# One transformer layer with top-2 experts on one core: shared down product and last output projection in fp32, residual kept feature-major, the last head's list reordered

**Profile.** How to read it: one execution, slowest core, us unless ns; L and a number is a source line. 1 busy time by engine, 2 the same in 40 slices (tenths; PEclk the granted TensorE clock), 3 DMA queues, 4 the chain that set the end, 5 groups by cost and what they waited for, 6 DMA issues and landing times. The chain is left out here.

```text
span 992.4 us, 25979 instructions
## 1 busy us (share of the span) xinstructions
PE 924.8 (93%) x10330; PEld 776.1 (78%) x10330; DVE 740.9 (75%) x1775; ACT 713.3 (72%) x891; POOL 729.9 (74%) x460
## 2 busy tenths in 40 slices
PE   7889999999999999999999999999999787779992
PEld 5458888888888888888888888888887575669992
DVE  4978797878878786978797868778784667756664
ACT  4048888888888888788888888898889752335661
POOL 1328888888898888888989888898889845064442
PEclk8879999999999999999999999999999978879996
DMA  3321434343544444535414040404032015111214
GB/s 104 85 64 23 94 77 118 78 109 78 118 88 99 98 112 104 124 84 122 105 39 111 31 110 25 117 25 102 6 83 99 39 69 192 31 44 52 58 56 135
DMA packets 70103, 82.03 MB, mean 83 GB/s; under 512 B 8784, under 2 KB 53970, under 8 KB 67936
## 3 DMA queue, kind: packets, MB, share of 16 engines
q1 hardware_dynamic: 67712, 76.14, 31.1%
q0 software_dynamic: 2272, 4.24, 1.2%
HBM read 21.81 MB, written 25.30 MB: 47 GB/s over the span
## 5 line engine op out<-in xcount | busy, mean ns | idle before, releaser
L583 POOL TENSOR_TENSOR p_lo<-prob,p_hi 128x1024 f16<-128x1024 f32 x320 | 617.5, 1947 | 136.9 <-ACT p_hi L685 135.7
L684 ACT ACTIVATE prob<-st,p_bias 128x1024 f32<-128x1024 f32 x320 | 329.7, 1030 | 124.4 <-PE st L1276 98.0
L685 ACT ACTIVATE p_hi<-st,p_bias 128x1024 f16<-128x1024 f32 x320 | 327.7, 1024 | 0.0
L979 DVE TENSOR_REDUCE row_max<-bg 128x1 f32<-128x512 f32 x384 | 255.4, 685 | 14.6 <-PE bg L1201 9.1
L1275 PE MATMUL st<-big 128*128 128x512 f32 (+3 forms) x640 | 242.8, 382 | 3.0 <-ACT p_hi L685 1.7
L1201 PE MATMUL bg<-big 128*128 128x512 f32 (+3 forms) x640 | 236.5, 400 | 4.5 <-DVE v_parts L969 2.1
L1307 PE MATMUL pv<-v_parts,p_hi 128*128 128x65 f16 x2176 | 235.9, 194 | 1.8 <-POOL p_lo L583 1.8
L1307 PEld LDWEIGHTS pv<-v_parts,p_hi 128*128 128x128 f16 x2176 | 200.5, 96 | 45.5 <-issue 32.6
L1309 PE MATMUL pv<-v_parts,p_hi 128*128 128x64 f16 x2176 | 234.6, 195 | 0.0
L1276 PE MATMUL st<-big 65*128 65x512 f32 (+3 forms) x640 | 233.2, 370 | 0.0
L1311 PE MATMUL pv<-v_parts,p_lo 128*128 128x65 f16 x2176 | 233.0, 192 | 0.0
(11 more groups left out here) (224 smaller groups left out, 1227.9 us busy)
## 6 DMA issues: line engine op xcount, KB each, us to landing
big<-big SPq DMA_DIRECT2D x192, 128.0 KB, 2.3
row_dram<-fill SPq DMA_DIRECT2D x8, 1300.0 KB, 9.4
big<-part_dram SPq DMA_DIRECT2D x8, 1088.0 KB, 7.8
big<-big SPq DMA_DIRECT2D x16, 512.0 KB, 4.3
part_dram<-stage_parts SPq DMA_DIRECT2D x32, 176.0 KB, 3.2
part_dram<-stage_parts SPq DMA_DIRECT2D x16, 192.0 KB, 3.8
stage_raw<-ffn_w SPq DMA_DIRECT2D x16, 176.0 KB, 3.0
v_parts<-row_dram SPq DMA_DIRECT2D x39, 65.0 KB, 1.8
```

Of the source, the lines that this page charges most:

```text
L583: nc.gpsimd.tensor_tensor(o, a, b, ALU.subtract).then_inc(p_lo_ready, 1)
L684: nc.scalar.activation(o32, src, ACT.Exp, bias=p_bias[:], scale=D ** -0.5)
L685: nc.scalar.activation(o16, src, ACT.Exp, bias=p_bias[:], scale=D ** -0.5).then_inc(exp_done, 1)
L979: nc.vector.tensor_reduce(row_max[:, t, c:c + 1], bank, AX_X, ALU.max).then_inc(bg_drained, 1)
```

**Starting point.**

- median of 3 runs: 994.2 us (993.31 to 994.36)
- profiled execution, its own time: 994.17 us
- its span in the trace: 992.4 us
- busy: PE, DVE, ACT, POOL: 924.8, 740.9, 713.3, 729.9 us
- granted TensorE clock over the span: 0.957 of full speed

**Computes.**

```python
def attn(x):                       # x: 1 x 2048 x 128, 16 heads of 64
    q, k, v = split(einsum('bse,ehd->bshd', x, qkv_w) + qkv_b)
    p = softmax(where(tril, q k^T / 8, -big))
    return einsum('bqhd,hde->bqe', p v, out_w) + out_b
def ffn(x):                        # 8 experts and a shared one, hidden 352
    shared = (silu(x @ sg.T) * (x @ su.T)) @ sd.T
    topw, topi = top_k(softmax(x @ gate_w.T), 2); topw /= topw.sum()
    return shared + sum over the two chosen experts of topw * expert(x)
x = x + attn(layernorm(x))
x = x + ffn(layernorm(x))
```

**Patch.** The shared expert's down product is one fp32 product in place of a three-part one, so `h` is no longer split (`hidden_hi` and `hidden_lo` go). The same holds for the last head pair's output projection. The shared output is added to the residual before it is transposed (`base_sum`), and `turn` no longer writes the residual back. The inverse deviation of the first two blocks is computed for each block in its `turn` task, with scratch in a PSUM bank. The router chooses by logits; its exponentials and weights are computed after the tiles, and the weights are applied when the results are added. The list constants and `chosen` are bf16. Task lists, ring sizes (`HRING` 3, `XRING` 12) and the chunks of the way back (8) change.

```diff
-HRING, SRING = 2, 2
+HRING, SRING = 3, 2
-XRING, YRING, AHEAD = 8, 12, 2
+XRING, YRING, AHEAD = 12, 12, 2
...
-LAST_HEAD = {6: [("att_t", PAIRS - 1, 0)], 7: [("att_y", PAIRS - 1, 0)], 8: [("turn", 0)],
-             9: [("att_t", PAIRS - 1, 1)], 10: [("att_y", PAIRS - 1, 1)], 11: [("turn", 1)],
-             13: [("rows_t", 0)], 15: [("rows_t", 1)], 16: [("att_t", PAIRS - 1, 2), ("logits", 0)],
-             17: [("att_y", PAIRS - 1, 2)]}
+LAST_HEAD = {5: [("att_t", PAIRS - 1, 0)], 6: [("att_y", PAIRS - 1, 0)], 7: [("turn", 0)],
+             9: [("att_t", PAIRS - 1, 1), ("rows_t", 0)], 10: [("att_y", PAIRS - 1, 1)], 11: [("turn", 1)],
+             13: [("rows_t", 1)], 15: [("att_t", PAIRS - 1, 2)], 16: [("logits", 0)], 17: [("att_y", PAIRS - 1, 2)],
+             18: [("ranks", 0)], 19: [("turn", 2)]}
... (VectorE)
+            def inverse_deviation(t0, n, scratch):
+                t = slice(t0, t0 + n)
+                aside = [newton[:, 2 + k, 0:n] if scratch is None else scratch[:, 8 * k:8 * k + n] for k in range(3)]
+                variance, halved, copy = aside
+                own(nc.vector.tensor_scalar(variance, mean_var[:, t, 1], EPS, None, ALU.add))
...
+                for k, constant in enumerate(RSQRT_STEPS):
+                    other = y
+                    if scratch is not None:
+                        other = copy
+                        own(nc.vector.tensor_copy(copy, y))
+                    own(nc.vector.tensor_tensor(square, other, y, ALU.mult))
+                    own(nc.vector.tensor_tensor(square, square, var_half[:, 0:n], ALU.mult))
...
                 elif task[0] == "turn":
...
-                    nc.vector.tensor_copy(res[:, blk(b)], bank).then_inc(bg_drained, 1)
...
+                    if b < 2:
+                        att = ("att_y", PAIRS - 1, b)
+                        inverse_deviation(4 * b, 4, bg[:, NUMBER[att] % BGRING]).then_inc(bg_drained, 1)
+                        dve.wait_ge(bg_drained, drained(att))
+                        rows_of(attn, bank, b).then_inc(bg_drained, 1)
+                    elif b == 2:
+                        nc.vector.tensor_copy(x_rows, bank).then_inc(bg_drained, 1)
+                    else:
+                        dve.wait_ge(bg_drained, drained(("turn", 2)))
+                        own(inverse_deviation(8, 8, None))
+                        rows_of(attn, x_rows, 2).then_inc(ln_rows, 1)
+                        rows_of(attn, bank, 3).then_inc(bg_drained, 1)
...
-            def hidden_lo(q):
-                dve.wait_ge(h_hi_ready, q + 1)
-                wait(dve, down_done, q - HRING + 1)
-                nc.vector.tensor_tensor(h_lo[q % HRING], h32[q % HRING], h_hi[q % HRING], ALU.subtract
-                                        ).then_inc(h_lo_ready, 1)
...
+            def base_sum(b):
+                dve.wait_ge(down_done, FC * (b + 1))
+                nc.vector.tensor_tensor(res[:, blk(b)], res[:, blk(b)], pv[:, :], ALU.add).then_inc(shared_summed, 1)
... (VectorE, in the loop over tiles)
+                if i == 2:
+                    table(EARLY, TILES - EARLY)
+                if i == 3:
+                    top_differences()
+            router_weights()
+            rows = res[:, :].rearrange("p (t d) -> p t d", d=P)
+            for c in range(CHUNKS):
+                dve.wait_ge(y_landed[c], 16)
+                for r in range(2):
+                    for t in range(NT)[chunk(c)]:
+                        last = nc.vector.scalar_tensor_tensor(out=rows[:, t], in0=y_rows[:, t, r, :], scalar=top_w[:, t, r:r + 1],
+                                                              in1=rows[:, t], op0=ALU.mult, op1=ALU.add)
... (TensorE)
+                    if i == PAIRS - 1:
+                        nc.tensor.matmul(bank, wo_all[:, i, :], att_whole, start=True, stop=True).then_inc(bg_ready, 1)
+                        return
...
             def down(q):
-                pe.wait_ge(h_lo_ready, q + 1)
+                pe.wait_ge(h_ready, q + 1)
...
-                mm3(pv[:, :], shared_hi[:, d], shared_lo[:, d], h_hi[q % HRING], h_lo[q % HRING],
-                    c == 0, c == FC - 1).then_inc(down_done, 1)
+                nc.tensor.matmul(pv[:, :], shared_down[:, c * P:(c + 1) * P], h32[q % HRING], start=(c == 0),
+                                 stop=(c == FC - 1)).then_inc(down_done, 1)
...
+            gate_up_shared(0)
+            background_task(("att_t", PAIRS - 1, 3))
+            gate_up_shared(1)
+            background_task(("att_y", PAIRS - 1, 3))
+            gate_up_shared(2)
+            background_task(("turn", 3))
+            down(0)
+            gate_up_shared(3)
+            down(1)
+            gate_up_shared(4)
+            down(2)
+            gate_up_shared(5)
+            background_task(("rows_t", 2))
+            background_task(("rows_t", 3))
+            down(3)
+            down(4)
+            background_task(("logits", 1))
+            down(5)
+            gate_up_shared(6)
+            gate_up_shared(7)
+            background_task(("ranks", 1))
... (steps 8 to 11 with base 0 to 3 follow)
```

More of the change, by code:

```diff
@@ L49 @@
 FILLS = 8
+CHUNKS = 8
 V_SLOTS = ((8, 13), (5, 12))
@@ L134 @@
 PROLOGUE += [("v", 0, q) for q in range(4)] + max_tasks(0) + [("shift", 0)]
-TAIL = [("ranks", 0), ("att_t", PAIRS - 1, 3), ("att_y", PAIRS - 1, 3), ("turn", 2), ("turn", 3), ("rows_t", 2),
-        ("rows_t", 3), ("base", 0), ("logits", 1), ("base", 1), ("ranks", 1), ("base", 2), ("base", 3)]
+TAIL = [("att_t", PAIRS - 1, 3), ("att_y", PAIRS - 1, 3), ("turn", 3), ("rows_t", 2), ("rows_t", 3), ("logits", 1),
+        ("ranks", 1), ("base", 0), ("base", 1), ("base", 2), ("base", 3)]
 STAGED = [(e, j) for e in range(EXPERTS) for j in range(3)]
@@ L269, in layer_kernel @@
         up_terms = wr_flat[0][:, 32:96].rearrange("p (e f) -> p e f", e=EXPERTS)
[L270 to L277, removed]
+        sums = wr_flat[0][:, 96:96 + 2 * DUMP].rearrange("p (k i) -> p k i", k=2)
+        step = wr_flat[0][:, 192:200]
+        taken = wr_flat[0][:, 208:217]
+        first_row = wr_flat[0][:, 224:225]
+        count = [wr_flat[0][:, 240 + 8 * g:248 + 8 * g] for g in range(2)]
         silu = [pflat[:, k * BLK:(k + 1) * BLK] for k in range(SRING)]
         h32 = [pflat[:, (SRING + k) * BLK:(SRING + k + 1) * BLK] for k in range(HRING)]
-        h_hi = [split_flat[:, k * BLK:(k + 1) * BLK] for k in range(HRING)]
-        h_lo = [stage_parts[:, k * BLK:(k + 1) * BLK] for k in range(HRING)]
         tail = pflat[:, (SRING + HRING) * BLK:]
@@ L390, in tiles_of, with rows_done, chunk @@
             return slice(8 * g, 8 * g + 8)
+        def rows_done(eng, b):
+            if b == 2:
+                eng.wait_ge(ln_rows, 1)
+            else:
+                eng.wait_ge(bg_drained, drained(("turn", b)))
+        def chunk(c):
+            return slice(c * NT // CHUNKS, (c + 1) * NT // CHUNKS)
         block = ctx.enter_context(nc.Block())
@@ L482, in _ @@
             sp.wait_ge(st_ready, H * NG)
-            for e in range(3, 7):
+            for e in range(3, EXPERTS):
                 expert_weights(e)
-            sp.wait_ge(bg_ready, drained(("att_y", PAIRS - 1, 3)))
-            expert_weights(7)
             for i in range(TILES):
@@ L599, in _ @@
                         split_pair_weights(i + 1)
-                    if n == SPLIT_SLOT and s == 1 and i + 1 < PAIRS:
+                    if n == SPLIT_SLOT and s == 1 and i + 1 < PAIRS - 1:
                         split_out_weights(i + 1)
@@ L606, in scatter_rows @@
                 pool.wait_ge(places_ready, g + 1)
[L607 to L610, removed]
+                pool.wait_ge(ids_ready, 2)
+                rows_done(pool, 2 * g)
+                rows_done(pool, 2 * g + 1)
+                for r in range(2):
+                    if r:
+                        pool.wait_ge(second_ready, 2 * (g + 1))
+                    for t in range(8 * g, 8 * g + 8):
                         nc.gpsimd.indirect_dma_start(
                             out=row_dram[:, :], out_offset=bass.IndirectOffsetOnAxis(ap=place_u[:, r, t:t + 1], axis=0),
-                            in_=source, in_offset=None, bounds_check=CAP_ROWS - 1, oob_is_err=False
-                            ).then_inc(x_scattered[g], 16)
+                            in_=second[:, t, :] if r else attn[:, t, :], in_offset=None,
+                            bounds_check=CAP_ROWS - 1, oob_is_err=False).then_inc(x_scattered[g], 16)
             def scatter_y(i):
@@ L624, in _ @@
             pool.wait_ge(filled, 16 * FILLS)
-            for g in range(2):
-                scatter_rows(g)
+            scatter_rows(0)
+            scatter_rows(1)
             for i in range(TILES):
@@ L662, in stage_high, with router_exps @@
                 nc.scalar.copy(stage_hi[:, 0:w], stage_raw[:, 0:w]).then_inc(stage_hi_ready, 1)
-            def router_exps(g):
-                act.wait_ge(bg_drained, drained(("logits", g)))
```

(216 more changed lines are left out.)

275 lines of the change are left out of this document (102 added, 173 removed).

**After the run.** Faster: a run takes 2.4% less time than it did.

The changed kernel takes 969.5 us (median; 968.7 to 972.0), the one before 993.8 us on the same chip: a ratio of 0.976 (95% interval 0.974 to 0.979), faster. The prediction said 963 us, with a range of 952 to 976.

The account below looks back on a forecast made before the run. The prediction took waits, not one engine, to bound the kernel's end before the tiles, and TensorE the tiles. Last head -9, shared expert -22, tiles' small gains against +2, way back 0: sum -31, so 963 us, range 952 to 976.

Parts of the forecast that it names:

- That the splits, the rankings and their hops bound the shared expert: Shared expert: removing splits, casts, their hops, the softmax, the first ranking and most late-list work gives 44 us, -22 us.
- the chain that stays: Shared expert: turn, deviation, rows, transposes, logits, top two, ranks and places remain; stage estimated at 44 us.
- That one fp32 product saves TensorE nothing over three split ones: Shared expert: the fp32 product replacing three saves TensorE nothing, as fp32 products count two passes each.
- The last head at -9 us: Last head: deviation per block, work in PSUM and rows asked for two groups later give -9 us.
- The mechanism that it named for the slow deviation: Last head: two tiny steps of the inverse deviation take 1.97 and 2.04 us beside GpSimd's subtractions.
- 3 us in all had been allowed: Last head: some 3 us of new waits, kept within the -9 us.
- The strongest way to a slower kernel: Turns delay PV divisions, clock falls, shared-expert queues wait; head costs 6 us more, late scatter holds tiles: 998 us.
- The tiles: Routed experts' tiles: still bound by TensorE, 76.8 busy of 79.0 us; small gains against a +2 us cost.
- The ring of gathered tiles: Tiles: the longer ring of gathered tiles can give 1 to 2 us.
- a better clock there: Start of the tiles: a better granted clock can give 1 us.
- The late list inside the loop: Tiles: the late list now stops VectorE for 3 us inside the loop, +2 us.
- The way back at 0: Way back: a DMA wait of 6.9 us, with smaller pieces worth nothing readable, 0 us.

**Why the prediction was right in direction and range, and what it mis-sized.**

The forecast was 963 us in 952 to 976; the kernel took 969.5. The main cause of the gain is in the shared expert's stage, where TensorE waited less for VectorE and ScalarE: from its first product to the first tile's transposition it fell from 63.8 to 48.5 us, 15.3 of the 25.3 us between the two profiled spans. Two causes in it are shown. With the down product alone in fp32 the old kernel's stage took 58.5 us, with the ranking alone in bf16 58.6, with both 52.9, where the full change has 48.5. So 5.3 us are the casting and splitting that stood between a step and its down product, 5.2 us are two rankings that held TensorE, and the other 4.4 us come with the new lists and the router's work moved away. That last part was not separated further. In the new list the fp32 product matters far more: with the split put back there, TensorE waited 18.9 us for split halves, the stage took 65.2 us and the kernel was about 18 us slower. So the new list gave nothing in this stage without the fp32 product (with the split placed behind each step; no other place was tried), and the product gave 5.3 us with the old list and 16.7 with the new one.

That the total came within 6.5 us is partly luck: the tiles gave 4 us more than forecast and hid some of the other misses.

Point by point:

- **That the splits, the rankings and their hops bound the shared expert** was right. The size was off: the prediction forecast 44 us for a stage that it ended at the start of the first tile's products, and there it was 66.4 us before and 49.6 after (811.8 to 861.4), so -17 and not -22 us. The mis-sized part is the chain that stays, turn, deviation, rows and what follows. TensorE waits 3.7 us behind the last turn, deviation and rows, and then runs at a granted clock of 0.56 for the next 6 us; of its 8.6 us of waits in the stage this is the longest. Busy time in stretches of the changed kernel (start and end, length; busy PE, PEld, DVE, ACT, POOL; granted clock, DMA share, GB/s):

```profile
811.80:820.60 8.80, 8.80 (x45) 6.36 (x41) 5.49 (x20) 3.10 (x6) 6.91 (x7) 1.00 1.01 419
820.60:824.80 4.20, 0.53 (x2) 0.00 (x0) 3.99 (x16) 0.30 (x1) 3.05 (x4) 0.83 0.93 357
824.80:831.00 6.20, 6.19 (x14) 4.25 (x15) 3.83 (x12) 0.60 (x1) 4.72 (x5) 0.56 0.17 57
```

- **That one fp32 product saves TensorE nothing over three split ones** was right, but not its reason, that such products count two passes each. The trace keeps two records for one, and its time is that of nearly four passes:

```profile
817.85 1.02 PE L1389 MATMUL pv<-prob,shared_down 128*128 128x512 f32 x2
818.31 0.79 PE L1178 MATMUL st<-xn_hi,shared_hi 128*128 128x512 f32 x1
818.94 0.39 PE L1179 MATMUL st<-xn_lo,shared_hi 128*128 128x512 f32 x1
```

  The down product of 128x512 at 817.85 us pushed the next two products so that the second started at 818.94; less one pass of 0.23 us it held the array 0.86 us, where three passes take 0.70, at a granted clock of 1.00. The Trainium skill, page "FP8 and Floating Point Precision", section "TensorE Precision Notes", has true fp32 as four passes; 0.86 against 0.23, 3.7 passes, agrees.

- **The last head at -9 us** was too much: -4.8 in the head itself (51.7 to 46.9). The mechanism that it named for the slow deviation, tiny VectorE operations beside GpSimd's subtractions, was right, and worth more than the whole term: with the scratch of the two early deviations back in SBUF the head took 59.2 us instead of 46.9. But the new list costs the head too, as its trace shows; no run moved the turns alone. It puts each turn (5.2 us of VectorE, 774.6 to 779.9) ahead of the PV divisions, TensorE waits 3.1 us for them, the granted clock of that stretch is 0.62, and ACT is idle 6.35 us in one piece where 3 us in all had been allowed:

```profile
777.50:784.00 6.50, 3.43 (x34) 3.33 (x34) 4.79 (x16) 2.92 (x3) 5.20 (x3) 0.62 0.00 0
```

  The strongest way to a slower kernel that the prediction named, turns that delay the divisions, is thus partly what happened. With the scratch in SBUF it happens in full: the head is then 7.5 us longer than before the change, where this way had been put at 6. On VectorE waiting for GpSimd the Trainium skill, page "SBUF — State Buffer", section "Who interferes with whom", says that a VectorE operation with two SBUF inputs, or a tensor_scalar in a two-port mode, and a GpSimd operation that reads SBUF exclude each other for a whole instruction. The traces agree: 1.97 to 2.04 us for operations on 4 or 8 elements with scratch in SBUF, 0.17 for the same ones in PSUM while GpSimd ran.

- **The tiles**, forecast at nothing in sum, gave 6.0 us, 4.3 of them behind the mark that the prediction used. The ring of gathered tiles, put at 1 to 2 us, gave more: with a ring of 8 put back the tiles took 91.0 us instead of 88.6, and between the kernel before and the changed one the tiles' transpositions from the eighth on take 69.6 us and 65.5, 4.1 less, because none waits for gathered rows any more. At the start, VectorE's late list (the table of the later tiles) and the residual's sum had held the second tile, and a better clock there came as forecast: 0.6 us between the second and the fifth tile. These are TensorE's rows of before, then of after:

```profile
881.41 0.32 PE L1401 MATMUL pv<-ident,v_parts 128*128 128x128 f32 x1 [0.98 <-issue]
884.28 0.45 PE L1401 MATMUL pv<-ident,v_parts 128*128 128x128 f32 x1 [2.55 <-DVE shared_hi L1112]
```

```profile
860.33 0.33 PE L1443 MATMUL pv<-ident,v_parts 128*128 128x128 f32 x1 [0.78 <-issue]
861.43 0.45 PE L1443 MATMUL pv<-ident,v_parts 128*128 128x128 f32 x1 [0.77 <-DVE shared_hi L1130]
...
869.47 0.27 PE L1443 MATMUL pv<-ident,v_parts 128*128 128x128 f32 x1
...
872.38 0.30 PE L1443 MATMUL pv<-ident,v_parts 128*128 128x128 f32 x1 [0.21 <-DVE shared_hi L1130]
...
874.80 0.27 PE L1443 MATMUL pv<-ident,v_parts 128*128 128x128 f32 x1
```

  The first two tiles were 2.9 us apart and are 1.1 us apart now. The late list inside the loop had been put at +2 us and cost 1.1: while VectorE is busy with it (869.0 to 871.1 us), two distances are 2.91 and 2.42 us, where the others are 2.11, although TensorE's waits there are only two of 0.21 us.

- **The way back at 0** missed +1.8 us. The weights are now applied there, in 32 operations of 128x128 instead of 8 additions of 128x512. Before, the landing of the last piece stood ahead of its two additions; the chain of waits of the kernel before ends so:

```profile
981.35 6.91 DMA big<-y_dram
988.26 0.02 issue
988.28 0.70 DVE res L1143
988.99 0.02 issue
989.01 0.69 DVE res L1145
```

  VectorE had hardly a gap there even so: its eight additions took 5.9 us from the first piece on, of which it was busy 5.5. After, the pieces are there and VectorE is the chain, 9.5 us of it from 955.3 us on:

```profile
952.48 2.74 DMA big<-y_dram
...
955.32 0.62 DVE res L1166 x2
...
964.20 0.35 DVE res L1166
```

  9.5 us for the 32 operations against 5.9 us (983.8 to 989.7) for the eight is +3.6, VectorE starts 1.4 us earlier after TensorE's last product (6.4 against 7.8 us), and the last store is 0.4 us shorter: +1.8. The term left out VectorE's work.

By the prediction's marks the misses of the terms are +5.2 in the shared expert, +3.2 up to its first product, +1.8 on the way back and -4.3 in the tiles, 5.9 together. The kernel was 6.5 us slower than 963; its profiled execution lies 0.6 below the median.

**What to carry to other kernels.**

A hop removed between two steps of a chain gains only as much as the list around it lets it: here the same edit shortened the stage by 5.3 us in the old order and by 16.7 in the new one, so try it in both. When small scalar chains on VectorE run while GpSimd streams from SBUF, put their scratch in PSUM; that alone was worth 12 us here in the new order. Look at what a shorter tail adds per instruction, too: moving a factor from a stage where VectorE had room to the last stage lengthened VectorE's work there from 5.9 to 9.5 us, with nothing behind it to hide in.

**What the runs showed of the hardware that was not expected.**

- With its scratch in SBUF, an operation of VectorE on four elements lasted 1.98 to 2.04 us, until GpSimd's running subtraction ended (within 0.1 us), for three instructions in a row, while GpSimd ran three subtractions of 2.1 us. With at least one operand in PSUM all thirteen of a deviation lasted 0.16 to 0.17 us, the last ten of them (776.6 to 778.5 us) while GpSimd subtracted (776.4 to 782.7).
- After 4.2 us with TensorE busy for 0.5, the granted clock was 0.56 of full speed for the next 6.2 us, near the lower of its two levels (0.5 of full speed is 1.2 GHz), although TensorE was busy for 6.19 of them.
- One fp32 product of 128x512 held the array 0.86 us at a granted clock of 1.00, where the three split products that it replaces took 0.70.
- With eight pieces of 256 KB instead of four of 512 KB, VectorE could start on the first rows 6.4 instead of 7.8 us after TensorE's last product.
